# Queries scaled per block instead of per key turn, and a new row order in the tables of expert sums

**Profile.** How to read it: one execution, slowest core, us unless ns; L and a number is a source line. 1 busy time by engine, 2 the same in 40 slices (tenths; PEclk the granted TensorE clock), 3 DMA queues, 4 the chain that set the end, 5 groups by cost and what they waited for, 6 DMA issues and landing times.

```text
span 2281.3 us, 43082 instructions
## 1 busy us (share of the span) xinstructions
PE 1875.0 (82%) x11890; PEld 1267.9 (56%) x11938; DVE 1542.2 (68%) x3822; ACT 1093.5 (48%) x3069; POOL 1371.2 (60%) x1265
## 2 busy tenths in 40 slices
PE   4547676799889988889999999997775999999920
PEld 3435453355555555445554455444764888999920
DVE  6999988888888888855555555665654544433348
ACT  3736563233333333446666665663651444555533
POOL 1174343777777777767777777773674666544433
PEclk8869887899999999999999999998556999999965
DMA  8411011222333222333334333466674555555583
GB/s 306 138 43 35 25 29 25 75 88 86 90 87 90 87 90 87 92 91 113 113 112 121 113 112 112 122 110 94 223 235 120 99 99 99 103 104 105 104 244 131
DMA packets 160920, 248.21 MB, mean 109 GB/s; under 512 B 26161, under 2 KB 122803, under 8 KB 160756
## 3 DMA queue, kind: packets, MB, share of 16 engines
q0 software_dynamic: 64496, 144.32, 26.4%
q1 hardware_dynamic: 93300, 99.37, 14.1%
q10 hardware_dynamic: 2960, 2.57, 0.4%
HBM read 182.25 MB, written 63.91 MB: 108 GB/s over the span
## 4 chain that ended last, share of the span: by engine, by line
PE 34%; POOL 6%; DVE 5%; issue 5%; DMA 5%; ACT 2%; DVEq 1%; SPq 1%; POOLq 0%; ACTq 0%
PE bqk L2121 7%; PE b L1852 6%; PE bank L2101 5%; PE bank L1977 3%; POOL z_dram L804 3%; PE bqk L1988 3%; DMA mid<-z_dram 2%; POOL big L795 2%; PE b L1866 2%; DMA big<-xn_dram,big 2%; PE b L2091 1%; DVE big L1634 1%; PE b L1854 1%; PE bqk L1996 1%; PE bqk L1995 1%
## 5 line engine op out<-in xcount | busy, mean ns | idle before, releaser
L795 POOL DMA_INDIRECT big<-xn_dram,big x832 | 853.3, 1026 | 300.3 <-issue 225.9
L1852 PE MATMUL b<-big 128*128 128x256 f32 x1468 | 414.1, 410 | 9.5 <-DVE acc L1400 4.8
L1852 PEld LDWEIGHTS b<-big 128*128 128x128 f32 x1468 | 272.6, 200 | 175.5 <-DVE acc L1400 78.0
L1400 DVE TENSOR_TENSOR acc<-acc,b 128x256 f32 x465 | 194.1, 417 | 209.4 <-PE b L1852 155.3
L824 POOL DMA_INDIRECT sum_dram<-mid,idxy x113 | 175.4, 1552 | 227.1 <-ACT mid L1067 132.8
L934 ACT ACTIVATE big<-big 128x128 f32<-128x128 f32 x832 | 265.5, 403 | 33.4 <-PE b L1852 15.7
L2101 PEld LDWEIGHTS bank<-late,mid 128*128 128x128 f32 x1808 | 220.5, 194 | 8.0 <-issue 2.4
L2101 PE MATMUL bank<-late,mid 128*128 128x128 f32 x1808 | 223.1, 277 | 0.0
L2121 PE MATMUL bqk<-big,mid 128*128 x896 | 215.5, 383 | 0.0
L993 ACT ACTIVATE big<-bank 128x512 f32<-128x512 f32 (+1 forms) x208 | 102.3, 578 | 161.3 <-PE bank L1977 161.3
L1726 DVE TENSOR_TENSOR mid<-bqk,mid 128x256 f32<-128x256 f32 x112 | 47.6, 425 | 189.2 <-PE bqk L2121 189.2
(11 more groups left out here) (336 smaller groups left out, 3518.8 us busy)
## 6 DMA issues: line engine op xcount, KB each, us to landing
big<-w SPq DMA_DIRECT2D x32, 512.0 KB
mid<-z_dram SPq DMA_DIRECT2D x114, 130.0 KB, 2.1
mid<-b SPq DMA_DIRECT2D x113, 128.0 KB, 3.3
big<-xn_dram,big POOLq DMA_INDIRECT x832
sum_dram<-mid SPq DMA_DIRECT2D x19, 640.0 KB, 11.7
big<-sum_dram SPq DMA_DIRECT2D x18, 640.0 KB, 8.8
acc<-x_pad SPq DMA_DIRECT2D x10, 640.0 KB, 7.5
xn_dram<-big SPq DMA_DIRECT2D x9, 640.0 KB, 3.3
```

Of the source, the lines that this page charges most:

```text
L795: pool.indirect_dma_start(out=gx[t % GB], out_offset=None, in_=xn_dram, in_offset=bass.IndirectOffsetOnAxis(ap=dstA[:, t:t + 1], axis=0)). ...
L1400: v.tensor_tensor(mine, mine, ps_pair[p % 2][:, C * j:C * (j + 1)], ALU.add).then_inc(s_add, 1)
L1852: a = pe.matmul(ps_pair[p % 2][:, 0:C], wd[t % (2 * EB)], gx[t % GB], start=(j == 0), stop=(j == 1))
```

**Timings so far.**

| what | value |
|---|---|
| time, median of 3 | 2281.03 us (2279.97 to 2282.6) |
| profiled execution, own time | 2283.11 us |
| profiled execution, span | 2281.3 us |
| granted TensorE clock, mean | 0.891 |
| busy: TensorE, VectorE, ScalarE, GpSimd | 1875.0, 1542.2, 1093.5, 1371.2 us |
| first to last bias add of the key turns | 378.9 to 959.2 us |
| expert loop, by the chain of waits | about 1740 to 2190 us |
| last stage: first load issued, end | 2195.0, 2281.3 us |

**Task.**

```python
xn = layernorm(x)
x  = x + segment_sum(edge_weight[:, None] * xn[src], dst) + mix(xn)
x  = x + ffn(layernorm(x))

# mix: scale = 32 ** 0.25
q, k, v = split(xn @ Wqkv.T + bqkv)              # per head
qn = normalize(q * scale) * (scale * temperature) # t / max(norm(t), 1e-12)
kn = normalize(k) * scale
y  = 0.5 * einsum(qn, qn, sum_n kn kn v1) + scale**2 * einsum(qn, sum_n kn v1) + scale**4 * sum(v1)
out = (y[..., 1:] / y[..., :1]) @ Wproj.T + bproj

# ffn: z is the normalized row; two of 16 experts
y = z + w_a * expert_a(z) + w_b * expert_b(z)
return layernorm(y) * gamma + beta
```

**Change tried.** In a key turn the bias add is split in two; the one for q writes straight into the node's row of `rows`, unscaled. The chain of small operations on the norms loses one maximum and one multiplication by a factor, and the reciprocal is taken of the eight key norms only. ScalarE squares q and k in two instructions and takes two roots, the one for q into a table `nrmq`. The multiplication of q by its factor leaves the turn: `scale_queries(b)` does it for a block of four tiles, the first ahead of `finish_moments`, the others in the first half of the block before; TensorE waits for it before it transposes a block. In the sum tables a unit's rows lie so that a partition's five rows are one contiguous stretch of DRAM, and the last stage waits for each unit's loads instead of two units' together.

```diff
 # VectorE, key turn
-                v.tensor_tensor(qkvb, bqk[:, 0:2 * C], bqkv_b, ALU.add).then_inc(s_bias, 1)
+                if s == 0:
+                    v.wait_ge(s_xnst, 16 * NU)
+                mark(v.tensor_tensor(qrow(s), bqk[:, 0:C], bqkv_b[:, 0:C], ALU.add))
+                v.tensor_tensor(qkvb, bqk[:, C:2 * C], bqkv_b[:, C:2 * C], ALU.add).then_inc(s_bias, 1)
...
                 v.wait_ge(s_sq, s + 1)
+                if s:
+                    v.wait_ge(s_nq, s)
                 link(v.tensor_reduce(ss, sq.rearrange("p (g d) -> p g d", d=D), AX.X, ALU.add))
-                link(v.scalar_tensor_tensor(out=ss, in0=ss, scalar=1e-30, in1=ssc, op0=ALU.max, op1=ALU.mult))
+                link(v.tensor_tensor(ss, ss, ssc, ALU.max))
                 v.sem_inc(s_ask, 1)
...
                 v.wait_ge(s_act, NU + s + 1)
-                link(v.tensor_scalar(nrm, nrm, EPS_N, None, ALU.max))
                 link(v.reciprocal(rn, nrm))
-                link(v.tensor_tensor(rn, rn, fac, ALU.mult))
...
-                v.tensor_tensor(qrow(s).rearrange("p (h d) -> p h d", h=H), qh, rq.broadcast_to([P, H, D]), ALU.mult
-                                ).then_inc(s_qr, 1)
                 join()
 # VectorE, per block of four tiles
+            def scale_queries(b):
+                w = width(b)
+                by = nrmq[:, QB * b:QB * b + w, :]
+                link(v.reciprocal(by, by))
+                link(v.tensor_tensor(by, by, fac.unsqueeze(1).broadcast_to([P, w, H]), ALU.mult))
+                mine = rows[:, QB * b:QB * b + w, :].rearrange("p t (h d) -> p (t h) d", d=D)
+                v.tensor_tensor(mine, mine, by.rearrange("p t h -> p (t h)").unsqueeze(2).broadcast_to([P, w * H, D]), ALU.mult).then_inc(s_qr, 1)
 # VectorE, query_half
                 next_proj(0)
                 edges(0)
+                if a == 0 and b < NQB - 1:
+                    scale_queries(b + 1)
 # VectorE, between key turns and finish_moments
+            v.wait_ge(s_nq, NK)
+            scale_queries(0)
 # ScalarE, key turn
-                act.activation(sq, qkvb, ACT.Square).then_inc(s_sq, 1)
-                answer(NORM_ASKS + s, nrm, ss, ACT.Sqrt)
+                act.activation(sq[:, 0:C], rows[:, s, :], ACT.Square)
+                act.activation(sq[:, C:2 * C], qkvb, ACT.Square).then_inc(s_sq, 1)
+                answer(NORM_ASKS + s, nrm, ss[:, H:2 * H], ACT.Sqrt, scale=SCALE ** -2)
+                act.activation(nrmq[:, s, :], ss[:, 0:H], ACT.Sqrt, scale=SCALE ** -2).then_inc(s_nq, 1)
 # TensorE, turn_q
+                pe.wait_ge(s_qr, b + 1)
 # sum tables
+        def unit_rows(table, u, n):
+            return table[u * U * P:(u + 1) * U * P, :].rearrange("(p r) c -> p r c", r=U)[:, 0:n, :]
-                sp.dma_start(sum_dram[0][u * U * P:(u * U + n) * P, :].rearrange("(u p) c -> p u c", p=P),
-                             zt5[u % 3][:, 0:n, 0:C]).then_inc(s_zst[u % 3], 16)
+                sp.dma_start(unit_rows(sum_dram[0], u, n), zt5[u % 3][:, 0:n, 0:C]).then_inc(s_zst[u % 3], 16)
-                    sp.dma_start(a[:, 0:n, :], sum_dram[k][u * U * P:(u * U + n) * P, :].rearrange("(u p) c -> p u c", p=P)
-                                 ).then_inc(s_zl[u // 2], 16)
+                    sp.dma_start(a[:, 0:n, :], unit_rows(sum_dram[k], u, n)).then_inc(s_zl[u], 16)
-            done(pool.iota(tokU[:], [[P, U]], base=0, channel_multiplier=1, allow_small_or_imprecise_dtypes=True))
+            done(pool.iota(tokU[:], [[1, U]], base=0, channel_multiplier=U, allow_small_or_imprecise_dtypes=True))
-                v.wait_ge(s_zl[u // 2], 64)
+                v.wait_ge(s_zl[u], 32)
```

More of the change, by code:

```diff
@@ L220, in program @@
         bprojE = part([P, C])
+        assert NK * H <= 2 * C
+        nrmq = big[:, used[0] - 2 * C:used[0] - 2 * C + NK * H].rearrange("p (t h) -> p t h", h=H)
         bvT = part([P, 2])
@@ L225, in program @@
         temp_b = part([P, H])
-        fac = part([P, 2 * H])
+        fac = part([P, H])
         ssc = part([P, 2 * H])
@@ L237, in program @@
         scratch0 = used[0]
-        qkvb = part([P, 2 * C])
+        qkvb = part([P, C])
         sq = part([P, 2 * C])
         ss = part([P, 2 * H])
-        nrm = part([P, 2 * H])
-        rn = part([P, 2 * H])
+        nrm = part([P, H])
+        rn = part([P, H])
         kd = [part([P, H, DW]) for _ in range(2)]
@@ L501, in program @@
         s_qr = sem("s_qr")
+        s_nq = sem("s_nq")
         s_kx = sem("s_kx")
@@ L554, in program @@
         s_xb = sem("s_xb")
-        s_zl = sems("s_zl", NU // 2)
+        s_zl = sems("s_zl", NU)
         s_cst = sem("s_cst")
@@ L1444, in key_turn @@
                 v.wait_ge(s_act, NU + s + 1)
-                link(v.tensor_scalar(nrm, nrm, EPS_N, None, ALU.max))
                 link(v.reciprocal(rn, nrm))
-                link(v.tensor_tensor(rn, rn, fac, ALU.mult))
                 if s == NK - 1:
[L1449 to L1453, removed]
+                    link(v.tensor_scalar(rn, rn, vmask, None, ALU.mult))
+                kh = qkvb.rearrange("p (h d) -> p h d", h=H)
+                rk_ = rn.unsqueeze(2)
                 if s >= 2:
@@ L1458, in key_turn @@
                 mark(v.tensor_tensor(kd[k][:, :, D:DW], kh[:, :, 0:16], rk_.broadcast_to([P, H, 16]), ALU.mult))
-                if s == 0:
-                    v.wait_ge(s_xnst, 16 * NU)
-                v.tensor_tensor(qrow(s).rearrange("p (h d) -> p h d", h=H), qh, rq.broadcast_to([P, H, D]), ALU.mult
-                                ).then_inc(s_qr, 1)
                 join()
@@ L1638, in _ @@
             v.wait_ge(s_const, NCONST)
-            mark(v.memset(fac[:, H:2 * H], SCALE))
-            mark(v.memset(ssc[:, 0:H], SCALE * SCALE))
-            mark(v.memset(ssc[:, H:2 * H], 1.0))
+            mark(v.memset(ssc[:, 0:H], (EPS_N / SCALE) ** 2))
+            mark(v.memset(ssc[:, H:2 * H], EPS_N ** 2))
             mark(v.memset(crun[:], 0.0))
@@ L1648, in _ @@
                     v.wait_ge(s_cload, NCLOAD)
-                    mark(v.tensor_scalar(fac[:, 0:H], temp_b, SCALE * SCALE, None, ALU.mult))
+                    mark(v.tensor_copy(fac, temp_b))
                     v.wait_ge(s_bp, 1)
```

**Outcome.** The edit saved 1.1% of the run time.

| | before | after |
|---|---|---|
| time, median | 2281.82 us (2279.97 to 2283.13, 4 runs) | 2257.45 us (2256.5 to 2257.95, 4 runs) |
| ratio after to before, 95% interval | | 0.9893 [0.9876, 0.991] |
| profiled execution, span | 2281.3 us | 2255.1 us |
| granted TensorE clock, mean | 0.891 | 0.904 |
| busy: TensorE, VectorE, ScalarE, GpSimd | 1875.0, 1542.2, 1093.5, 1371.2 us | 1849.1, 1531.3, 1100.8, 1370.6 us |

What follows compares the result with a forecast made beforehand. The prediction took VectorE to bound the key turns and TensorE the queries. From 2281 us it took 24.5 for the turns, added 1 for the scalings and took 3 for the last stage: about 2254 us, between 2246 and 2268.

Steps and rivals of the forecast that it cites:

- VectorE paces the key turns: Key turns, about 11.9 us each: VectorE, busy 333 of 380 us, sets the pace; TensorE has about a microsecond's slack a turn.
- The small operations: Key turn's norm chain: maximum and factor removed save 0.42 us together with their waits, the shorter reciprocal about 0.05 us.
- The query product: Key turn: removing the query multiplication, 0.42 us alone, saves about 0.3 us of VectorE's queue because it overlaps its neighbours.
- What the split adds: Key turn: two bias adds instead of one add 0.16 us, ScalarE's split square about 0.04 us.
- that discount: Key turns: 27 us counted as 24 to 25, since TensorE and the gathers come close to the new 11.4 us period.
- The scalings: Queries: thirteen scalings, 23 us in all, fall into VectorE's gaps and the wait for the last moments; 1 us charged.
- The last stage: Last stage: first add waits for two loads instead of four, about half of 6.7 us; 3 us saved.
- the order counted as nothing: Sum tables: the new row order was counted as nothing outside the last stage's term.
- The other side: Key turns held by TensorE and gathers, 23 us of scaling delaying the matmul stream: 2301 us; slower was given 0.04.

**Why the prediction was right, and which terms were off.**

**The outcome and its cause.** The forecast was 2254 us, within 2246 to 2268, faster; 2257.45 us was measured, 24.4 us below the kernel before. The main cause is the key turn of VectorE, which fell from 11.98 to 11.50 us; with the turns and queries changed alone the kernel took 2263.64 us against 2278.77. Within the turn it is the shortened chain on the norms, which lost a maximum, a factor and half of a reciprocal: the way through it, from the add into `acc` to the first key product, fell from 1.04 to 0.57 us (medians over the turns), and with two operations of 8 columns put back the kernel took 2279.29 us against 2278.97 for the kernel before, so the turns' gain was gone.

**VectorE paces the key turns: right.** TensorE at a granted clock of 0.86 or 1.00 over a turn made about 0.1 us of difference at most to the old turns (11.94 to 11.99 against mostly 11.88 us). And when one register read was moved out of VectorE's chain, with no work taken away, the turn fell to 10.8 us and the kernel to 2226.98 us.

**The small operations, 0.42 us of chain and 0.05 of reciprocal: right.** 0.47 us together were measured, and 0.41 for two such operations put back. What counted was the spacing of starts with the wait between, some 0.2 us each.

**The query product, 0.3 us of queue: mis-sized, it gave 0.11.** It had been issued behind the two key products and ahead of a wait for their end, so most of it ran in time in which VectorE would have stood still. Put back in that manner it cost 0.10 us a turn (the kernel took 2264.3 us against 2255.45, 4.4 of them in the turns with edges); put back so that the wait covers its end too, 0.33 us (0.76 against 0.43 us from the second key product to the shifted ones), and the kernel took 2274.03 us. The forecast took the spacing of starts for the cost without asking what the next instruction waits for. The Trainium skill, "VectorE: DVE Perf Modes", section "Rules for kernel authors", advises for chained VectorE operations to minimize their number and not the semaphores. The traces here agree on the small chained ones, about 0.2 us each with 0.17 us of work. For the product, which nothing in the chain reads, the number of operations doesn't decide: the same instruction cost 0.10 or 0.33 us by what the wait behind it covered.

**What the split adds, 0.16 + 0.04 us: near in sum.** 0.07 us for the adds, since they overlap, and 0.08 for ScalarE's second square. The forecast's own terms, 0.3 + 0.42 + 0.05 less 0.16 and 0.04, make 0.57 us and not the 0.55 it gave. All told the turn gave 0.48 us, and the turns 23.1 us (2.0 in the first four, 21.1 in the rest), where 27 had been counted and 24 to 25 been trusted. The measured parts make 0.43 us; the 0.05 left are no more than what goes with TensorE's clock, which stayed at 1.00 in the shorter turns and had been 0.86 in about every second one, a term that the forecast did not have. The reason given for that discount, TensorE and the gathers coming close, was not the one: with a turn of 10.8 us they still kept up. So it was luck that the discounted figure came near: the product had been priced 0.19 us a turn too high, and the discount, the cheaper split and the clock made most of that good.

**The scalings, 23 us of work for 1 us: right.** (Thirteen times 1.2 + 0.5 us are 22, not 23.) Twelve lie in the query stage: it took 590.1 us before and 591.0 after in the profiled pair, and 588.9 and 590.7 on average over five profiles of either kind, so 1 to 2 us for the twelve. Doing them twice made it 593.0. The first one lies in a wait, and moving it gained nothing. The stretch behind the last key turn did grow by 1.4 us in the profiled pair; the sum had no such term. Three other profiles with the old turns have 0.5 to 0.9 us of that already, and the rest of the cause stays open.

**The last stage, 3 us: mis-sized, it gave 5.6.** The principle held, half the loads to wait for and half the wait, but the size did not: 6.7 us had been read as the old wait, from a timeline whose window began at 2195 us; the first load was issued at 2190.0 and the wait was 11.6 us, half of which is 5.8. The wait per unit alone made the kernel 4.0 us faster by medians (5.7 in the stage by the profile), the row order alone 0.2 us, within its uncertainty. So the order counted as nothing was nothing, although it raised the flow of the loads from 385 to 422 GB/s: VectorE, at 7.2 us a unit against 3.4 us for the unit's loads, is what ends there.

**The sum.** The turns gave 1.4 us less than the 24.5 trusted, the last stage 2.6 us more than its 3, and the stretch behind the turns and the queries took 2.3 us more where 1 had been charged; the errors all but cancel, which is luck. The profiled pair comes to 26.2 us. Two further terms of it are no part of the change: its first stretch was 2.3 us longer (the first bias add starts at 377.4 to 381.7 us over all profiles), and its gate and expert stages were 2.1 us shorter (603.6 to 606.6 us in other runs of either kind). The medians, 24.4 and 24.7 us apart in two groups, lie a little below the pair; runs of one kernel differ by 1.5 to 10 us.

**The other side did not come.** The feared case was a key turn held at its length with the scalings landing on the matmul stream, 2301 us; neither half happened.

**What to carry to other kernels.**

On an engine that paces a loop, price an operation by what becomes of the starts around it: a tiny one in a chain of waits cost 0.2 us here, a 0.42 us product between an operation and the wait for it 0.10 us. Bulk work of the pacing engine can move to a stage that another engine paces: 22 us of added work cost 2.5 us there. But look first at the gaps of constant length in the loop, and at what the engine's sequencer does in them, since one early register read was worth more than the whole change (27 to 31 us against 24). When a wait is measured from a timeline, make sure that its first event lies inside the window and not on its edge.

**What the runs showed of the hardware.**

A register read from SBUF on VectorE's instruction stream, placed behind a wait on the engine's own result, left it idle for 0.95 us; ahead of the waits the same gap was 0.32 us. The read's own records take 0.31 us for the load and 0.19 for the register operations; the profile's waits put the gap down to TensorE or to VectorE's previous instruction. An operation of 8 columns, 0.17 us long, in a chain of waits took 0.2 us of the chain. Loads with 5 KB instead of 1 KB in a row took 0.65 instead of 1.62 us to issue (medians) and flowed at 422 instead of 385 GB/s.
